# First MLP of a two-layer gated Mamba kernel: gates broadcast by DMA, silu as one ScalarE function, steps in a new order

## The chip, the cores and the metric

One Trainium2 chip (trn2), one core. The time is the device time of the core in microseconds, the median of several runs. Engines are named TensorE (PE in the rows; PEld is its weight load), VectorE (DVE), ScalarE (ACT), GpSimd (POOL) and SyncE (SP), which issues all DMAs.

## The reference

Input x is 4 x 256 x 256. Two layers follow each other; each has a gated cross branch and a gated MLP, added to x with gains tanh(g):

```
for layer in 0, 1:
    y = mamba(ctx) * silu(layernorm(x))          # selective scan, 256 channels, 16 states
    x = x + tanh(g_xattn[layer]) * y
    h = layernorm(x)
    x = x + tanh(g_ffn[layer]) * mlp(layer, h)

mlp 0:  scores = sigmoid(h @ gate_w.T); the best 2 of 8 experts, scores normalised to sum 1
        sum over experts e of  gate_e * (silu(h @ w1_e.T) * (h @ w3_e.T)) @ w2_e.T
        plus a shared expert of the same shape with gate 1; 176 hidden units each
mlp 1:  (gelu_tanh(h @ G.T) * (h @ U.T)) @ D.T, 2048 hidden units, weights unpacked from 4-bit codes
```

## The kernel before

The 1024 tokens are halves of 512 (HT). Each layer does each half once, so there are four scans (phases 0 to 3, 16 states each: scan steps s0 to s63) and four MLP passes (k = 1 to 4; passes 1 and 2 are the first MLP). Phase 1 runs beside pass 1, phase 2 beside the end of pass 1 and pass 2, phase 3 beside the end of pass 2 and pass 3.

Every engine runs its own instructions in order; semaphores tie them together. The order is written out by hand in ORDER (lines 115 to 178): each word is a step, each engine walks through the words and does its part of the step, if it has one. `up1.3 tanh1.3 mul1.3 cb1.3 down1.3` are the steps of tile 3 in pass 1; `s20.0 s20.1` are scan step 20 for the two halves of the channels; x is the normalisation and routing ahead of a pass, z, p, c, i and lead the preparation of a scan, gate its end, post the end of a pass, deq, unpack and split the second MLP's weights.

A scan step: VectorE makes dBu (L1057) from a row of B (Bs) and runs the recurrence (L1064) on dA, which ScalarE makes with exp (L759) one step ahead; each half waits for the scan of the step before. GpSimd multiplies by the row of C (L922), and TensorE adds the product into Y (L541), two steps behind. SP fetches rows of B and C, broadcast to 128 partitions, from a scratch in HBM (`spread`, L407 to L415), two steps ahead, into rings of 3 buffers.

A tile of the first MLP (1584 hidden units: 8 experts of 176 and the shared expert, 13 tiles of 128 with the last of 48) goes through these steps:

- up (L606): TensorE makes h1 and h3 in two PSUM banks of 512 columns. All users of these two banks (up, gate, the scan's preparation) take them by turns; `passing` (L462) makes the next user wait for the reader of the last.
- tanh (L848): ScalarE writes tanh(h1/2) to thf (L859). thf is one buffer, so this waits for the act of the tile before.
- mul (L1149): VectorE makes (tanh + 1) * h1 (L1156) and then that times h3 (L1160). The factor 2 is taken back by halving the gain.
- cb: TensorE broadcasts the tile's gates with a matmul of the owner matrix (64 x 128, which expert a row belongs to) with cT (L642), ScalarE copies the bank to cbs (L869), GpSimd multiplies thf by cbs into act (L954). The gates are kept as a high and a low part, rows 0 and 32 on, made at x step 4 (L825 on ScalarE, L1115 on VectorE).
- down (L645): TensorE multiplies act by w2 into DN (L666), placed one or two tiles later in ORDER.

The first VectorE pass and the wait for its bank:

```
nc.vector.scalar_tensor_tensor(thf[0:r, :], thf[0:r, :], 1.0, up1[0:r, :],
                               ALU.add, ALU.mult).then_inc(s1_done, 1)
...
    h1, h3 = (s1_done, fi + 1), (s2_done, fi + 1)
```

ScalarE uses tanh and exp, silu (conv, and the gate of z at L804), softplus (L741) and gelu (L861). Where the function's table isn't the active one, the compiler puts a table load ahead of the activation; it has the activation's line in the rows.

Of the kernel before, what the change touches and what calls it, by code (L numbers as in the profile page):

```python
# [115 lines left out]
i0.0 i0.1 c0.0 c0.1 i1.0 i1.1 p0.0 p0.1 z0.0 c1.0 z0.1 z0.2 z0.3 c1.1 p0.2 lead0 s0.0 s0.1 p1.0 s1.0 p1.1 s1.1  # L116
   s2.0 p1.2 s2.1 s3.0 s3.1 s4.0 s4.1 i2.0 s5.0 s5.1 c2.0 i2.1 s6.0 s6.1 s7.0 s7.1 c2.1 i3.0 s8.0 s8.1 s9.0 s9.1
   c3.0 i3.1 s10.0 s10.1 s11.0 s11.1 c3.1 s12.0 s12.1 s13.0 s13.1 s14.0 s14.1 s15.0 s15.1 lead1 gate0.0 gate0.1
   gate0.2 gate0.3 s16.0 x1.0 s16.1 x1.1 s17.0 s17.1 x1.2 s18.0 x1.3
up1.0 tanh1.0 mul1.0 x1.4 s18.1 cb1.0 s19.0 s19.1 z1.0 z1.1  # L120
# [34 lines left out]
up3.9 tanh3.9 s59.1 s60.0 mul3.9 s60.1 split37  # L155
up3.10 tanh3.10 down3.8 down3.9 unpack11 s61.0 mul3.10 deq11 split38
up3.11 tanh3.11 down3.10 s61.1 down3.11 mul3.11 split39 s62.0 s62.1 s63.0 s63.1
up3.12 tanh3.12 gate3.0 mul3.12 split40
up3.13 tanh3.13 gate3.1 mul3.13 split41 gate3.2 gate3.3
# [11 lines left out]
up4.9 tanh4.9 down4.8 mul4.9 split53 dsplit4.9
up4.10 tanh4.10 mul4.10 split54 down4.9 dsplit4.10
up4.11 tanh4.11 mul4.11 down4.10 split55 dsplit4.11
up4.12 tanh4.12 mul4.12 split56 down4.11 dsplit4.12
up4.13 tanh4.13 down4.12 mul4.13 split57 dsplit4.13
# [39 lines left out]
def banks_of(order):  # L215
# [1067 lines left out]
```

## Time and profile before

| what | value |
|---|---|
| median of 3 runs | 553.77 us (552.37 to 554.07) |
| profiled execution, its time | 551.88 us |
| its span, first to last instruction | 550.1 us |
| TensorE busy | 504.1 us, 92% of the span |
| VectorE busy | 399.4 us, 73% |
| ScalarE busy | 294.8 us, 54% |
| GpSimd busy | 296.7 us, 54% |
| DMA | 40.61 MB, mean 74 GB/s |

A share of busy time is an average over stretches with different limits. A wait is put down to what ended last before it. Idle time of an engine that does not bound costs nothing by itself.

### The profile page before, as it was taken

How to read it: one execution, taken by the hardware profiler on the slowest of the kernel's cores; microseconds unless marked ns; L12 is line 12 of the kernel's file. 1: busy time of each engine (PE TensorE's matmuls, PEld its weight loads, DVE VectorE, ACT ScalarE, POOL GpSimd, SP SyncE). 2: the span in 40 equal slices, each digit the busy share in tenths (PEclk: the TensorE clock that was granted, in tenths of full speed). 3: DMA queues.
4: the chain of work that ended last, by engine and by line, in shares of the span. 5: the costliest groups of instructions: out<-in, count | busy, mean ns of one | idle time of the engine just before them, and what ended most of it. 6: DMA issues, size and time to landing. Idle time of an engine off the chain costs nothing. (4 is left out here: it accounts for less than half of the span.)

```text
span 550.1 us, 5021 instructions
## 1 busy us (share of the span) xinstructions
PE 504.1 (92%) x1418; PEld 258.8 (47%) x1418; DVE 399.4 (73%) x512; ACT 294.8 (54%) x476; POOL 296.7 (54%) x271
## 2 busy tenths in 40 slices
PE   5969999559999999998999999998998999999995
PEld 2323444144444444443433443345555655688883
DVE  3459787788988789995976698698797974343442
ACT  3596777253337544433346353445788953455542
POOL 0135565475856466761756285684575783245541
PEclk9777999959999999997999999898999999999999
DMA  7900000221313324130233322132435300000001
GB/s 209 364 22 1 2 0 20 95 95 48 106 57 114 122 73 138 53 120 19 71 80 104 95 88 105 56 96 58 108 96 141 117 1 1 19 20 0 1 1 38
DMA packets 25755, 40.61 MB, mean 74 GB/s; under 512 B 4392, under 2 KB 10200, under 8 KB 25728
## 3 DMA queue, kind: packets, MB, share of 16 engines
q1 hardware_dynamic: 25728, 40.30, 24.0%
q8 instruction: 11, 0.18, 0.1%
q14 instruction: 16, 0.13, 0.1%
HBM read 39.04 MB, written 1.25 MB: 73 GB/s over the span
## 5 line engine op out<-in xcount | busy, mean ns | idle before, releaser
L922 POOL TENSOR_TENSOR hC<-hs,Cs 128x512 f32<-128x512 f32 x128 | 184.2, 1456 | 76.9 <-DVE hs L1064 47.5
L1064 DVE TENSOR_TENSOR_SCAN hs<-dA,dBu 128x512 f32<-128x512 f32 x128 | 151.4, 1213 | 20.1 <-ACT dA L759 14.7
L541 PE MATMUL Y<-hC,id_sb 128*128 128x512 f32 x256 | 122.4, 605 | 2.2 <-POOL hC L922 2.0
L759 ACT ACTIVATE dA<-delta,nA 128x510 f32<-128x510 f32 x128 | 86.5, 686 | 67.3 <-DVE hs L1064 66.9
L621 PE MATMUL PB<-early,w_sb 128*128 128x512 f32 (+1 forms) x208 | 101.2, 632 | 3.1 <-DVE xT L1108 1.3
L625 PE MATMUL PB<-xT,wr 128*128 128x512 f32 x384 | 99.2, 407 | 4.1 <-ACT thf L861 2.9
L625 PEld LDWEIGHTS PB<-xT,wr 128*128 128x128 f32 x384 | 72.2, 190 | 26.6 <-issue 6.8
L666 PE MATMUL DN<-act_t,w_sb 128*128 128x512 f32 (+1 forms) x168 | 78.6, 596 | 0.1
L541 PEld LDWEIGHTS Y<-hC,id_sb 128*128 128x128 f32 x256 | 46.9, 191 | 61.9 <-issue 51.4
L954 POOL TENSOR_TENSOR act_t<-thf,cbs 128x512 f32<-128x512 f32 (+1 forms) x26 | 35.5, 1364 | 65.1 <-ACT cbs L869 60.1
L1057 DVE TENSOR_TENSOR dBu<-du,Bs 128x1024 f32<-128x1024 f32 x48 | 70.2, 1462 | 0.1
L621 PEld LDWEIGHTS PB<-early,w_sb 128*128 128x128 f32 (+1 forms) x208 | 39.3, 196 | 54.0 <-issue 47.4
L934 POOL TENSOR_TENSOR wr<-wG,wr 128x256 fp32r<-128x256 f32 x32 | 27.1, 847 | 65.2 <-ACT wr L837 65.2
L666 PEld LDWEIGHTS DN<-act_t,w_sb 128*128 128x128 f32 (+1 forms) x168 | 31.3, 189 | 35.7 <-issue 33.7
L1164 DVE TENSOR_TENSOR act_t<-thf,PB 128x512 f32<-128x512 f32 x32 | 21.9, 685 | 27.9 <-PE PB L625 16.5
L869 ACT ACTIVATE cbs<-PB 128x512 f32<-128x512 f32 (+1 forms) x26 | 15.5, 596 | 40.6 <-PE PB L642 40.6
L859 ACT ACTIVATE thf<-PB 128x512 f32<-128x512 f32 (+1 forms) x26 | 15.4, 593 | 37.3 <-PE PB L621 23.1
L1146 DVE TENSOR_TENSOR low_high<-act_t,low_high 128x512 fp32r<-128x512 f32 x16 | 17.3, 1079 | 24.2 <-ACT low_high L846 24.1
L1156 DVE SCALAR_TENSOR_TENSOR thf<-thf,PB 128x512 f32<-128x512 f32 (+1 forms) x26 | 17.6, 675 | 21.8 <-ACT thf L859 21.6
L861 ACT ACTIVATE thf<-PB 128x512 f32<-128x512 f32 x32 | 19.2, 599 | 23.9 <-PE PB L625 23.8
L669 PE MATMUL DN<-low_high 128*128 128x512 f32 x96 | 24.8, 393 | 2.0 <-DVE low_high L1146 2.0
L1160 DVE TENSOR_TENSOR thf<-thf,PB 128x512 f32<-128x512 f32 (+1 forms) x26 | 17.9, 687 | 6.6 <-PE PB L621 5.0
(132 smaller groups left out, 524.4 us busy)
## 6 DMA issues: line engine op xcount, KB each, us to landing
Bs<-rows SPq DMA_DIRECT2D x48, 256.0 KB, 3.6
Cs<-rows SPq DMA_DIRECT2D x48, 256.0 KB, 3.3
w_sb<-in_w1T SPq DMA_DIRECT2D x1, 1584.0 KB, 11.6
w_sb<-in_w3T SPq DMA_DIRECT2D x1, 1584.0 KB, 15.0
w_sb<-in_w2T SPq DMA_DIRECT2D x1, 1536.0 KB, 18.3
x_sb<-in_x SPq DMA_DIRECT2D x1, 1024.0 KB, 8.1
pk<-in_pkG SPq DMA_DIRECT2D x4, 256.0 KB, 2.8
qs<-in_scG SPq DMA_DIRECT2D x32, 32.0 KB, 2.0
```

Of the source, the lines that this page charges most:

```text
L541: nc.tensor.matmul(Y[j][:, :], id_sb[:, :], hC[:, j, s % RC, :], start=False, stop=(n == DS - 1)).then_inc(y_done[j], 1)
L621: mm = nc.tensor.matmul(bank[0:rows, :], w13_sb[:, 2 * which + hk, t * P:t * P + rows], xF[:, k % 2, hk, :], start=(hk == 0), stop=(hk == 1))
L625: mm = nc.tensor.matmul(bank[0:rows, :], wr[:, fi % RW, w, 2 * which + hk, 0:rows], xT[:, k % 2, v, hk, :], start=(hk == 0 and n == 0), st ...
L666: mm = nc.tensor.matmul(DN[hm][:, :], w, act_t[0:rows, fi % 2, :], start=(t == 0), stop=(t == last))
L669: mm = nc.tensor.matmul(DN[hm][:, :], vr[:, w, hm * P:(hm + 1) * P], a_parts[v], start=(t == 0 and n == 0), stop=(t == last and n == 2))
L759: nc.scalar.activation(dA[j][:, :].rearrange("p (b l) -> p b l", b=HB)[:, :, 1:L], delta[:, ph % 2, j, :].rearrange("p (b l) -> p b l", b= ...
L922: nc.gpsimd.tensor_tensor(hC[:, j, s % RC, :], hs[:, s % RH, j, :], Cs[:, s % RBC, :], ALU.mult).then_inc(hc_ready, 1)
L934: ins = nc.gpsimd.tensor_tensor(wr[:, fi % RW, 1, a, :], src, wr[:, fi % RW, 0, a, :].bitcast(F32), ALU.subtract)
L954: nc.gpsimd.tensor_tensor(act_t[0:r, fi % 2, :], thf[0:r, :], cbs[0:r, :], ALU.mult).then_inc(act0_ready, 1)
L1057: nc.vector.tensor_tensor(dBu[:, s % RU, :, :], du[:, ph % 2, :, :], row.unsqueeze(1).broadcast_to([P, NJ, HT]), ALU.mult).then_inc(dBu_re ...
L1064: nc.vector.tensor_tensor_scan(hs[:, s % RH, j, :], dA[j][:, :], dBu[:, s % RU, j, :], 0.0, ALU.mult, ALU.add).then_inc(h_ready, 1)
L1164: nc.vector.tensor_tensor(act_t[:, fi % 2, :], thf[:, :], up3[:, :], ALU.mult).then_inc(act1_ready, 1)
```

## The change

It touches passes 1 and 2 (the first MLP) and ORDER.

- Tiles 0 to 10 hold the eight routed experts (11 x 128 = 8 x 176 rows), tiles 11 and 12 the shared one. GT = 11 is the number of gated tiles.
- The owner matrix, its load and copy, the gate matmul and the copy of its bank are gone. The gates are transposed to cT (8 x 512, no low part), copied by ScalarE, written by SP to the scratch in HBM (`write_gates`) and broadcast from there by SP to the rows of each tile (`load_gates`: one DMA for each expert in the tile, 18 for the 11 tiles), into a ring of RG = 3 buffers. Three tiles are loaded at x step 4; the load of tile t+3 stands at cb of tile t and waits for that tile's act.
- ScalarE writes silu(h1) to thf; VectorE's mul has one pass, thf times h3. For tiles 11 and 12 it writes act itself and GpSimd does nothing. h1's bank is free after the silu. The gain is not halved.
- ORDER is relaid: mostly down steps, scan steps and z and gate steps change places by a few words. Of the start, z0 moves ahead of p0 and conv, and p1.0 ahead of s0; lead1 moves behind gate0.

Core of the diff:

```diff
+def experts_of(g):
+    lo = g % GT * P
+    return [(e, max(e * FE, lo) - lo, min((e + 1) * FE, lo + P) - lo)
+            for e in range(lo // FE, (lo + P - 1) // FE + 1)]
+def gate_fills(g):
+    return sum(len(experts_of(q)) for q in range(g % RG, g + 1, RG))
...
-up1.1 tanh1.1 mul1.1 cb1.1
-up1.2 tanh1.2 s20.0 down1.0 s20.1 s21.0 s21.1 mul1.2 cb1.2 s22.0 down1.1
-up1.3 s22.1 s23.0 tanh1.3 down1.2 s23.1 mul1.3 cb1.3
+up1.1 tanh1.1 s19.0 down1.0 s19.1 z1.0 mul1.1 z1.1 cb1.1
+up1.2 tanh1.2 s20.0 s20.1 mul1.2 cb1.2
+up1.3 s21.0 tanh1.3 s21.1 s22.0 s22.1 z1.2 down1.1 down1.2 s23.0 s23.1 mul1.3 cb1.3
...
-up3.6 down3.5 s57.0 s57.1 tanh3.6 z3.3 unpack10 s58.0 s58.1 mul3.6 split34
-up3.7 down3.6 deq10 tanh3.7 mul3.7 split35
+up3.6 tanh3.6 s57.0 unpack10 s57.1 s58.0 mul3.6 split34
+up3.7 down3.6 deq10 tanh3.7 mul3.7 split35 z3.3 s58.1
...
-            keys.append((first_tile(at[0]) + at[1], "gate"))
...
-        c2 = sb("c2", [P, NT, SELK])
-        cT = sb("cT", [SELK, 2, HT], F32R)
+        c2 = sb("c2", [P, NT, E])
+        cT = sb("cT", [E, HT])
-        cbs = sb("cbs", [P, HT])
+        cbs = sb("cbs", [P, RG, HT])
...
-            sp.dma_start(owner_f, owner).then_inc(ld_m, 16)
...
+            def write_gates(k):
+                sp.wait_ge(cT_ready, k)
+                sp.dma_start(rows[0, (k - 1) * E:k * E, :], cT[:, :]).then_inc(gates_written, 16)
+            def load_gates(g):
+                sp.wait_ge(gates_written, 16 * (g // GT + 1))
+                if g >= RG:
+                    sp.wait_ge(act0_ready, first_tile((g - RG) // GT + 1) + (g - RG) % GT + 1)
+                for e, a, b in experts_of(g):
+                    row = g // GT * E + e
+                    sp.dma_start(cbs[a:b, g % RG, :], rows[0, row:row + 1, :].broadcast_to([b - a, HT])).then_inc(g_filled[g % RG], 16)
...
+                elif what == "pre" and at[1] == 4:
+                    write_gates(at[0])
+                    for t in range(RG):
+                        load_gates((at[0] - 1) * GT + t)
+                elif what == "cb" and at[1] + RG < GT:
+                    load_gates((at[0] - 1) * GT + at[1] + RG)
...
-                    h1, h3 = (s1_done, fi + 1), (s2_done, fi + 1)
+                    h1, h3 = (th_ready, fi + 1), (s2_done, (k - 1) * GT + t + 1) if t < GT else (act0_ready, fi + 1)
...
-                nc.tensor.matmul(passing((fi, "gate"), cbs_ready, fi + 1)[0:rows, :], owner_r[:, t * P:t * P + rows],
-                                 cT[:, k % 2, :], start=True, stop=True).then_inc(cb_ready, 1)
...
-                    nc.scalar.activation(cT[:, k % 2, :], PB[bank_of[k, "c"]][0:SELK, :], ACT.Copy).then_inc(chi_ready, 1)
+                    if k > 1:
+                        act.wait_ge(gates_written, 16 * (k - 1))
+                    nc.scalar.activation(cT[:, :], PB[bank_of[k, "c"]][0:E, :], ACT.Copy).then_inc(cT_ready, 1)
...
-                    nc.scalar.activation(thf[0:rows, :], up1[0:rows, :], ACT.Tanh, scale=0.5).then_inc(th_ready, 1)
+                    nc.scalar.activation(thf[0:rows, :], up1[0:rows, :], ACT.Silu).then_inc(th_ready, 1)
...
-                nc.scalar.activation(cbs[0:rows, :], PB[bank_of[fi, "gate"]][0:rows, :], ACT.Copy).then_inc(cbs_ready, 1)
...
-                pool.wait_ge(cbs_ready, fi + 1)
-                pool.wait_ge(s2_done, fi + 1)
+                pool.wait_ge(g_filled[g % RG], 16 * gate_fills(g))
+                pool.wait_ge(s2_done, g + 1)
-                nc.gpsimd.tensor_tensor(act_t[0:r, fi % 2, :], thf[0:r, :], cbs[0:r, :], ALU.mult).then_inc(act0_ready, 1)
+                nc.gpsimd.tensor_tensor(act_t[:, fi % 2, :], thf[:, :], cbs[:, g % RG, :], ALU.mult).then_inc(act0_ready, 1)
...
-            link(nc.vector.tensor_scalar(tg[:, 2:3], tg[:, 2:3], 0.5, None, ALU.mult))
...
-                    nc.vector.scalar_tensor_tensor(thf[0:r, :], thf[0:r, :], 1.0, up1[0:r, :],
-                                                   ALU.add, ALU.mult).then_inc(s1_done, 1)
                     dve.wait_ge(h3_ready, fi + 1)
-                    dve.wait_ge(s1_done, fi + 1)
-                    nc.vector.tensor_tensor(thf[0:r, :], thf[0:r, :], up3[0:r, :], ALU.mult).then_inc(s2_done, 1)
+                    if t < GT:
+                        nc.vector.tensor_tensor(thf[:, :], thf[:, :], up3[:, :], ALU.mult).then_inc(s2_done, 1)
+                    else:
+                        dve.wait_ge(dn_done, fi - 1)
+                        nc.vector.tensor_tensor(act_t[0:r, fi % 2, :], thf[0:r, :], up3[0:r, :], ALU.mult).then_inc(act0_ready, 1)
```

## Rows read from the trace of the kernel before

**Rows 1.** The page's busy time of each engine over the whole span.

```profile
PE 504.1 (92%) x1418; PEld 258.8 (47%) x1418; DVE 399.4 (73%) x512; ACT 294.8 (54%) x476; POOL 296.7 (54%) x271
```

**Rows 2.** Stretches: length, busy (count) of PE, PEld, DVE, ACT, POOL; PEclk, DMA share, GB/s.

```profile
121.00:346.00 225.00, 218.32 (x520) 93.25 (x521) 187.81 (x244) 99.59 (x157) 132.26 (x101) 0.97 0.28 88
...
200.00:250.00 50.00, 48.11 (x135) 21.14 (x134) 46.72 (x59) 20.23 (x35) 34.34 (x26) 1.00 0.30 100
```

**Rows 3.** TensorE's waits from 121 to 346 us: us in total, times, longest.

```profile
PE PB L603 <- DVE thf L1156: 0.9, 1, 0.9
...
PE PB L502 <- DVE thf L1156: 0.7, 1, 0.7
...
PE PB L596 <- DVE thf L1156: 0.7, 1, 0.7
```

**Rows 4.** TensorE in order of time, around one gate matmul (L642).

```profile
198.22 0.50 PE L642 MATMUL PB<-cT,low_high 64*128 64x512 f32 x1
198.65 3.70 PE L541 MATMUL Y<-hC,id_sb 128*128 128x512 f32 x8
```

**Rows 5.** ScalarE's table loads and gate copies by line, whole span.

```profile
L759 ACT ACT_TABLE_LOAD x17 | 21.8, 1283 | 0.3
...
L869 ACT ACTIVATE cbs<-PB 128x512 f32<-128x512 f32 (+1 forms) x26 | 15.5, 596 | 40.6 <-PE PB L642 40.6
...
L861 ACT ACT_TABLE_LOAD x10 | 12.8, 1283 | 0.2
...
L719 ACT ACT_TABLE_LOAD x6 | 7.7, 1283 | 0.1
...
L741 ACT ACT_TABLE_LOAD x4 | 5.1, 1283 | 0.1
...
L804 ACT ACT_TABLE_LOAD x3 | 3.8, 1283 | 0.1
L859 ACT ACT_TABLE_LOAD x2 | 2.6, 1283 | 2.1 <-POOL act_t L954 2.1
...
L698 ACT ACT_TABLE_LOAD x1 | 1.3, 1283 | 0.7 <-PEq L1272 0.7
```

**Rows 6.** VectorE's pass (tanh + 1) * h1 in the page's groups of instructions.

```profile
L1156 DVE SCALAR_TENSOR_TENSOR thf<-thf,PB 128x512 f32<-128x512 f32 (+1 forms) x26 | 17.6, 675 | 21.8 <-ACT thf L859 21.6
```

**Rows 7.** ScalarE in order of time in the second MLP, 412 to 421 us.

```profile
412.71 1.28 ACT L804 ACT_TABLE_LOAD   x1
...
415.60 1.28 ACT L759 ACT_TABLE_LOAD   x1
...
418.44 0.40 ACT L837 ACTIVATE wr<-w_sb 128x256 fp32r<-128x256 f32 x1
418.86 1.28 ACT L861 ACT_TABLE_LOAD   x1
420.15 0.60 ACT L861 ACTIVATE thf<-PB 128x512 f32<-128x512 f32 x1
```

**Rows 8.** TensorE's waits for gelu (L861), whole span: total, times, longest.

```profile
PE PB L625 <- ACT thf L861: 2.9, 2, 2.6
```

**Rows 9.** DMA issues: count, KB each, median us from issue to landing.

```profile
Bs<-rows SPq DMA_DIRECT2D x48, 256.0 KB, 3.6
...
rows<-sp_q SPq DMA_DIRECT2D x3, 64.0 KB, 1.6
```

**Rows 10.** ScalarE in order of time: cT and the first gate copy of each pass.

```profile
127.47 0.59 ACT L825 ACTIVATE cT<-PB 64x512 fp32r<-64x512 f32 x1 [2.07 <-PE PB L603]
...
131.33 0.60 ACT L869 ACTIVATE cbs<-PB 128x512 f32<-128x512 f32 x1 [0.58 <-PE PB L642]
...
249.67 0.59 ACT L825 ACTIVATE cT<-PB 64x512 fp32r<-64x512 f32 x1 [2.35 <-PE PB L603]
...
251.81 0.60 ACT L869 ACTIVATE cbs<-PB 128x512 f32<-128x512 f32 x1 [1.55 <-PE PB L642]
```

**Rows 11.** TensorE's waits before 121 us: total, times, longest.

```profile
PE PB L522 <- ACT Cs L749: 2.6, 1, 2.6
```

More of the change, by code:

```diff
@@ L44 @@
 SELK = 64
+GT = E * FE // P
+RG = 3
 QC = 512
@@ L115 @@
 ORDER = """
[L116 to L120, printed above, removed]
-up1.1 tanh1.1 mul1.1 cb1.1
@@ L155 @@
[L155 to L159, printed above, removed]
+i0.0 i0.1 c0.0 c0.1 i1.0 i1.1 z0.0 p0.0 p0.1 z0.1 z0.2 c1.0 c1.1 p0.2 z0.3 lead0 p1.0 s0.0 s0.1 s1.0 p1.1 s1.1
+   s2.0 p1.2 s2.1 s3.0 s3.1 s4.0 s4.1 i2.0 s5.0 s5.1 c2.0 s6.0 s6.1 i2.1 s7.0 s7.1 c2.1 s8.0 s8.1 i3.0 s9.0 s9.1
+   c3.0 i3.1 s10.0 s10.1 s11.0 s11.1 c3.1 s12.0 s12.1 s13.0 s13.1 s14.0 s14.1 s15.0 s15.1 gate0.0 gate0.1
+   gate0.2 gate0.3 lead1 s16.0 x1.0 s16.1 x1.1 s17.0 s17.1 x1.2 s18.0 x1.3
@@ new lines @@
+up1.0 tanh1.0 mul1.0 x1.4 s18.1 cb1.0
+up1.1 tanh1.1 s19.0 down1.0 s19.1 z1.0 mul1.1 z1.1 cb1.1
+up1.2 tanh1.2 s20.0 s20.1 mul1.2 cb1.2
+up1.3 s21.0 tanh1.3 s21.1 s22.0 s22.1 z1.2 down1.1 down1.2 s23.0 s23.1 mul1.3 cb1.3
+up1.4 tanh1.4 unpack0 s24.0 s24.1 p2.0 mul1.4 cb1.4 s25.0 s25.1
+up1.5 tanh1.5 s26.0 s26.1 mul1.5 p2.1 down1.3 down1.4 deq0 cb1.5
+up1.6 s27.0 tanh1.6 s27.1 mul1.6 cb1.6
+up1.7 tanh1.7 z1.3 down1.5 s28.0 s28.1 mul1.7 cb1.7 p2.2 s29.0
+up1.8 tanh1.8 s29.1 s30.0 down1.6 down1.7 unpack1 mul1.8 deq1 cb1.8
@@ new lines @@
+up1.9 s30.1 s31.0 s31.1 down1.8 tanh1.9 lead2 mul1.9 cb1.9
+up1.10 tanh1.10 gate1.0 s32.0 down1.9 s32.1 s33.0 mul1.10 cb1.10 gate1.1 s33.1 gate1.2
+up1.11 gate1.3 tanh1.11 mul1.11 down1.10 x2.0 s34.0 s34.1 s35.0 s35.1 down1.11 x2.1
+up1.12 tanh1.12 s36.0 s36.1 s37.0 x2.2 mul1.12 unpack2 s37.1 x2.3
+up2.0 tanh2.0 mul2.0 x2.4 down1.12 cb2.0 post1.0 s38.0 s38.1 post1.1
+up2.1 tanh2.1 mul2.1 cb2.1 s39.0 s39.1
+up2.2 tanh2.2 s40.0 down2.0 down2.1 mul2.2 cb2.2 deq2
+up2.3 tanh2.3 down2.2 s40.1 s41.0 unpack4 mul2.3 cb2.3 z2.0 z2.1
@@ new lines @@
+up2.4 tanh2.4 mul2.4 p3.0 cb2.4 z2.2 down2.3 deq4
+up2.5 tanh2.5 s41.1 s42.0 mul2.5 cb2.5 p3.1 s42.1
+up2.6 tanh2.6 s43.0 mul2.6 unpack3 down2.4 down2.5 deq3 cb2.6
+up2.7 tanh2.7 s43.1 p3.2 down2.6 z2.3 mul2.7 cb2.7
+up2.8 s44.0 s44.1 down2.7 s45.0 tanh2.8 s45.1 mul2.8 cb2.8 s46.0 s46.1 s47.0 s47.1
+up2.9 tanh2.9 lead3 gate2.0 mul2.9 cb2.9
+up2.10 s48.0 gate2.1 tanh2.10 down2.8 s48.1 mul2.10 down2.9 s49.0 s49.1 gate2.2 cb2.10
+up2.11 tanh2.11 gate2.3 mul2.11 x3.0 s50.0 s50.1 x3.1 split26 down2.10
@@ L170 @@
 up4.8 down4.7 tanh4.8 mul4.8 split52 dsplit4.8
[L171 to L175, printed above, removed]
+up4.9 down4.8 tanh4.9 mul4.9 split53 dsplit4.9
+up4.10 tanh4.10 mul4.10 down4.9 split54 dsplit4.10
+up4.11 tanh4.11 down4.10 mul4.11 split55 dsplit4.11
+up4.12 tanh4.12 mul4.12 down4.11 split56 dsplit4.12
@@ L359, in flamingo_kernel @@
         rows_written = sem("rows_written")
+        gates_written = sem("gates_written")
+        g_filled = [sem(f"g_filled{n}") for n in range(RG)]
         b_filled, c_filled = [sem(f"b_filled{n}") for n in range(RBC)], [sem(f"c_filled{n}") for n in range(RBC)]
@@ L456, in _ @@
             sp.wait_ge(rows_written, 16 * (PH - 1))
+            sp.wait_ge(gates_written, 32)
         @block.tensor
@@ L689, in _ @@
             work = {"inp": inp, "conv": conv, "prep": prep, "lead": lead, "scan": scan, "gate": gate, "pre": pre, "up": up,
-                    "cb": cb, "down": down, "post": post}
+                    "down": down, "post": post}
             for what, *at in order:
@@ L887, in unpack @@
                 nc.scalar.activation(pb[:, :].bitcast(U8), pk[:, :].bitcast(U8)[:, ::4], ACT.Copy).then_inc(pb_ready, 1)
-            work = {"inp": inp, "conv": conv, "prep": prep, "lead": lead, "scan": scan, "z": z, "pre": pre, "split": split, "tanh": tanh, "cb": cb, "unpack": unpack,
+            work = {"inp": inp, "conv": conv, "prep": prep, "lead": lead, "scan": scan, "z": z, "pre": pre, "split": split, "tanh": tanh, "unpack": unpack,
                     "dsplit": dsplit, "post": post}
@@ L1111, in pre @@
                     route(k)
-                elif st == 4:
-                    dve.wait_ge(chi_ready, k)
-                    low = cT[32:SELK, k % 2, :]
-                    nc.vector.tensor_tensor(low, PB[bank_of[k, "c"]][32:SELK, :], low.bitcast(F32), ALU.subtract).then_inc(cT_ready, 1)
             def route(k):
+                if k == 1:
+                    dve.wait_ge(ld_m, N_M)
                 dve.wait_ge(er_ready, k)
```

93 lines of the change are left out of this document (27 added, 66 removed).

## The prediction

> **What bounds the kernel now.** I read four views in this order. The busy table first: TensorE is busy for 504.1 us, 92% of the span, ahead of VectorE's 73% [rows 1]. Then the busy time by stretch. All that the change rewrites runs from 121 us (up of tile 1.0) to 346 us. There TensorE is busy for 218.32 of 225 us, VectorE for 187.81 and ScalarE for 99.59 [rows 2]. So TensorE bounds this stretch, ScalarE has 125 us free, and VectorE comes close: 46.72 of 50 us between 200 and 250 us. Third, what TensorE waits for inside the stretch: it waits little, and three of the waits are for the VectorE pass that the change removes (0.9, 0.7 and 0.7 us at L603, L502 and L596, all on L1156) [rows 3]. Fourth, TensorE's order of time around one gate matmul: it starts at 198.22 and the next at 198.65, so a gate matmul occupies the full engine for 0.43 us, though its own row says 0.50 [rows 4]. That 0.43 is the unit of the gain.
>
> **Gate matmuls go.** 26 of them (13 tiles, two passes over the first MLP), each 0.43 us of the bounding engine: 26 x 0.43 = **-11.2 us**. With them go 26 ScalarE copies, 15.5 us [rows 5], the owner matrix and VectorE's low half of the gates.
>
> **The first VectorE pass goes.** The bank of h1 is released by the silu and no longer by L1156, so the three TensorE waits above go: 0.9 + 0.7 + 0.7 = **-2.3 us**. The rest of the pass, 26 x 0.675 us = 17.6 us [rows 6], lies beside TensorE's work and is worth nothing directly. It does make VectorE less close to a bound.
>
> **Silu instead of tanh: table loads.** Tanh and exp share a table, silu and exp do not: 26 tanh tiles between exps have only 2 loads on their line, gelu in the second MLP has 10, the silu of conv 6 [rows 5]. If I walk through ScalarE's steps in the order of before and count a load wherever the table changes (exp and tanh; silu; softplus; gelu), I get 43 loads, line by line those of the trace: 17 on L759, 10 on L861, 6 at conv, 4 on L741, 3 on L804, 2 on L859 and one on the very first activation [rows 5]. The same walk over the new order gives 91: silu has 25 more on its tiles and one less at a z step (it follows a silu), exp has 24 more. That is 24 added pairs, 48 x 1.283 = 61.6 us on ScalarE, less the 15.5 us of copies. Its work in the stretch becomes about 146 us of some 212, still below TensorE's 207. So the loads cost only what they delay.
>
> What does a pair delay? The stretch shows no such pair, so I take the nearest rows, gelu and exp by turns in the second MLP. A load runs flush between its neighbours: the copy from 418.44 lasts 0.40, the load starts at 418.86, the gelu behind it at 420.15 [rows 7], so a switch is 1.30 us and not more. Over these 10 pairs TensorE waited for gelu twice, 2.9 us together [rows 8], 0.29 us for a pair. The long one, 2.6 us, came where three loads (412.71, 415.60, 418.86) followed within 8 us [rows 7]. Ends: nothing, as for eight of the ten pairs, and 2.6 us for every pair. I take 0.29, the mean of the nearest rows: 24 x 0.29 = **+7.0 us**. What is late next is exp behind silu, hence VectorE's recurrence scan, then GpSimd's product and TensorE's sum. The sums run two steps behind the scans, which is the cover; if it is gone, a pair shows up to its second load.
>
> The Trainium skill (ScalarE: Activation LUTs, What ACT_TABLE_LOAD costs) puts a switch at about 1.28 us for the load plus a drain of about 1.38 us, 2.66 in all, and its rules for kernel authors say to do all of one set before switching. This change does the opposite. By that figure the added switches would be an estimated 128 us. The trace shows the first part and no drain beside it; the third rival works out what a dearer switch would do.
>
> **Gates by DMA.** A pass adds one write of the 8 gate rows and 18 broadcasts (1 or 2 a tile, 11 tiles). The write should land like the rows of B and C, 1.6 us, the broadcast like Bs, 3.6 us [rows 9]. From the start of the copy of cT that makes 0.6 + 1.6 + 3.6 = 5.8 us to the first gate. Now it is 131.33 + 0.60 - 127.47 = 4.5 us in the first pass and 251.81 + 0.60 - 249.67 = 2.7 us in the second [rows 10]. The first gates come 1.3 and 3.1 us later, 4.4 in all. In the first pass TensorE has the next tile's up ahead of the first down; in the second the last down and the transposes of post. Between 0 and 4.4 I take **+1.0 us**, near the low end because of that cover. All later gates are asked for three tiles ahead. The load of tile t+3 makes SP wait for GpSimd's act of tile t, and behind that stand the spreads of Bs and Cs for two scan steps later. GpSimd does its products in the same order, so the spread leaves no later than that act, and a 3.6 us landing fits into two steps. Cost nothing; without that cover a scan waits up to 3.6 us. The DMA engines are at 0.28 in the stretch [rows 2], and 22 x 256 KB more in 212 us are hidden.
>
> **Shared-expert tiles.** Four tiles lose GpSimd's product, as VectorE writes act directly. GpSimd is no bound; nothing.
>
> **Relaid order.** lead1 only moves past gate steps in which its engines have nothing. At the start, z steps and conv change places; the nearest wait there is 2.6 us, TensorE for the copy of C [rows 11]. Late, z3.3 moves one tile back, which could dissolve or make again the 2.6 us wait of rows 8. Nothing, with 2.6 us either way for each.
>
> **The sum:** -11.2 - 2.3 + 7.0 + 1.0 = **-5.5 us**. The profiled execution took 551.88 us (span 550.1 and 1.8 around it), 0.3% under the median 553.77. So 546.4 on its own scale, **548.3** against the median, 1.0% faster. About 0.3% (1.7 us) is what a measurement of this kernel can tell from no change.
>
> **Rivals.** *The switches become the step (slower).* Place: silu of a tile, queued with two loads between the exps of one scan step, in stretches like 200 to 250 us, where VectorE has only 3.3 us of 50 to spare [rows 2] and cannot wait for exp. With x us lost for each pair the change is -13.5 + 1.0 + 24x: it turns at x = 0.52 and is slower by over 0.3% from 0.59. If the whole second load shows, x = 1.28 and the time is 553.8 + 18.2 = 572; at half of it, 0.64, 557. For it: the 2.6 us wait. Against it: eight of ten pairs cost nothing, and the removed pass leaves VectorE about 0.68 us a tile. Chance 0.20.
>
> *The saving is taken up elsewhere (no change).* With TensorE relieved, VectorE's scans end last around 200 to 250 us, the late first gates count in full (4.4) and a pair costs about 0.38: -13.5 + 4.4 + 9.1 = 0, so 553.8. For it: VectorE's 93% there; against: 150 to 250 us loses VectorE work too. Chance 0.14.
>
> *A switch is twice as dear (much slower).* If each cost 2 x 1.30 us, ScalarE would have 99.6 - 14 + 48 x 2.6 = 210 us of work in 212 and would bound the stretch; the added 1.3 us a switch, 62 us, would all show: 553.8 - 12.5 + 62 = about 603. The Trainium skill's page named above is the reason to list it. The load's row excludes it nearly: chance 0.03. That no loads come at all is excluded by the 6 and 3 loads that silu has now.
>
> **Range and chances.** Faster by over 0.3%: 0.63, within: 0.14, slower: 0.23. With switches and first gates at nothing the time is 553.8 - 13.5 = 540.3; a part of the order's 2.6 us lowers that to 539. At the upper end the range takes in the first rival up to x = 0.70: -12.5 + 16.8 = +4.3, 558. Beyond lie some 0.14 above and 0.05 below. The forecast's own range is 539 to 552.
>
> **What would show it.** 91 table loads of 1.283 us; no matmul on cT; ScalarE near 341 us busy, TensorE near 493; TensorE's waits for thf or hC in the first MLP at 7 us or less. Wrong: TensorE idle by over 20 us between the first up and 335 us, exp ending VectorE's waits there, or the second MLP starting no earlier than now.

## The result, and the profile after

The changed kernel takes 529.93 us (median; 527.20 to 530.35), the kernel before 553.07 in the same session: a ratio of 0.9573 [0.9532, 0.9614], 4.3% faster. The forecast was 1.0%, and its range ended at 539. Run again beside other kernels (e11 below), the change came to 0.9574 [0.9553, 0.9596]. The profiled run took 530.35 us with a span of 528.6.

The page's busy time, against [rows 1]:

```profile
PE 485.2 (92%) x1392; PEld 253.8 (48%) x1392; DVE 380.3 (72%) x478; ACT 343.2 (65%) x498; POOL 298.4 (56%) x267
```

ScalarE has 48 us more work and TensorE 19 us less, and the time followed TensorE: 504.1 - 485.2 = 18.9 of the 21.5 us by which the span is shorter. The forecast had ScalarE near 341 us and TensorE near 493. ScalarE came as counted; TensorE came 8 us lower, so more than the gate matmuls had gone from it. The same two stretches as in [rows 2] (busy of PE, PEld, DVE, ACT, POOL, then granted clock, DMA share, GB/s):

```profile
121.00:346.00 225.00, 216.95 (x540) 95.81 (x539) 182.50 (x227) 157.59 (x195) 147.85 (x108) 0.98 0.40 117
200.00:250.00 50.00, 47.92 (x143) 22.34 (x142) 40.51 (x54) 33.00 (x45) 27.95 (x23) 1.00 0.33 104
```

VectorE has 9.5 us of 50 to spare in the second stretch and had 3.3. ScalarE's groups by line, against [rows 5]; silu of the tiles is L885, exp L783, gelu L887:

```profile
L783 ACT ACT_TABLE_LOAD x43 | 55.2, 1283 | 0.8
L885 ACT ACT_TABLE_LOAD x25 | 32.1, 1283 | 19.4 <-POOL act_t L972 19.0
L887 ACT ACTIVATE thf<-PB 128x512 f32<-128x512 f32 x32 | 19.1, 598 | 20.6 <-PE PB L657 20.5
...
L885 ACT ACTIVATE thf<-PB 128x512 f32<-128x512 f32 (+1 forms) x26 | 15.5, 596 | 5.5 <-PE PB L653 5.2
...
L887 ACT ACT_TABLE_LOAD x10 | 12.8, 1283 | 0.2
```

With 6, 4, 2 and 1 on four other lines these are the 91 loads of the forecast. The 19.0 us ahead of the loads on L885 are ScalarE's wait for thf to come free, not a price of the load. ScalarE in order of time around two tiles:

```profile
198.68 0.69 ACT L783 ACTIVATE dA<-delta,nA 128x510 f32<-128x510 f32 x1 [4.73 <-DVE hs L1070]
199.39 1.28 ACT L885 ACT_TABLE_LOAD   x1
200.68 0.60 ACT L885 ACTIVATE thf<-PB 128x512 f32<-128x512 f32 x1
201.30 1.28 ACT L783 ACT_TABLE_LOAD   x1
202.59 1.30 ACT L783 ACTIVATE dA<-delta,nA 128x510 f32<-128x510 f32 x2
205.01 1.28 ACT L885 ACT_TABLE_LOAD   x1 [1.11 <-POOL act_t L972]
```

A load starts 0.02 us after its neighbour ends and the function 0.01 after the load. One exp ahead of the pair from 199.39 on, ScalarE had stood idle for 4.73 us, waiting for VectorE's scan: it runs ahead of VectorE here, and such room can cover a pair. How much it covers, e3 and e8 measure below. What does get late is small: from 121 to 346 us VectorE's scans waited for exp 3.0 us in six waits, where it was 0.4 in one before. The waits of TensorE from the first up on (us in total, times, longest), against [rows 3] and [rows 8]:

```profile
PE PB L534 <- ACT thf L885: 2.8, 2, 2.0
PE DN L693 <- DVE low_high L1149: 2.0, 1, 2.0
PE DN L705 <- ACT zt L897: 1.6, 1, 1.6
PE PB L653 <- DVE x_sb L1104: 1.4, 2, 0.8
...
PE DN L690 <- POOL act_t L972: 0.6, 1, 0.6
PE PB L653 <- DVE xT L1114: 0.6, 1, 0.6
PE PB L657 <- ACT thf L887: 0.4, 1, 0.4
```

The three waits on the first pass are gone, the wait for gelu went from 2.9 to 0.4, and a new one for silu has come (L534, 2.8). The first down waits 0.6 us for the first act: that is all that TensorE shows of the gates' way through HBM. GpSimd waits for the gates only twice, for the first ones of each pass (2.45 and 10.20 us). Before, it waited 60.1 us in all for the copies of the gate bank (L869), 5.85 of it for the first ones of the second pass. From its list of waits after:

```profile
POOL act_t L972 <- DMA cbs<-rows: 12.7, 2, 10.2
```

From the start of the first up (121.00 us before, 119.89 after) to the transposes of post of the second pass (374.81 and 355.76) the stretch went from 253.8 to 235.9 us. TensorE's busy time in it fell from 244.2 to 226.3; its idle time is 9.6 us in both. So nothing is gained by fewer waits in sum; the busy time itself is shorter. The missing gate matmuls explain some 13 us of it, as worked out below. The rest, some 5 us, is mostly matmuls that ran slowly before: the same 208 matmuls of the ups are busy for 96.7 us (L653) where it was 101.2 (L621). One such place of before, in TensorE's order of time:

```profile
252.95 1.97 PE L681 MATMUL DN<-id_sb,zt 128*128 128x128 f32 x8 [1.18 <-ACT zt L879]
254.71 5.63 PE L621 MATMUL PB<-early,w_sb 128*128 128x512 f32 x8
260.27 0.50 PE L642 MATMUL PB<-cT,low_high 64*128 64x512 f32 x1
```

The granted clock in the stretch of the 5.63 us (the last three figures are clock, DMA share, GB/s; 0.50 is the level of 1.2 GHz):

```profile
253.00:259.50 6.50, 6.50 (x15) 3.77 (x16) 4.46 (x5) 1.52 (x4) 1.76 (x2) 0.55 0.11 38
```

The same place after the change:

```profile
244.02 1.98 PE L573 MATMUL Y<-hC,id_sb 128*128 128x512 f32 x4
245.84 1.04 PE L705 MATMUL DN<-id_sb,zt 128*128 128x128 f32 x8
246.72 3.60 PE L653 MATMUL PB<-early,w_sb 128*128 128x512 f32 x8
```

The new order puts a scan sum (L573) between the last down and the transposes, so that zt is ready. There is no wait, and the up behind it runs at the full clock: 3.60 us, not 5.63. Behind a wait of 1.18 us, 2.96 us more had been lost: 0.93 at the transposes (1.97 for 1.04) and 2.03 at the up.

### The profile page after: what moved, and what is told of

It is laid out like the page before. It is cut to its first block and busy times, and to the rows that moved or that the text cites. A ratio compares the mean times of both kernels' runs of the same rounds, so it can differ in the third digit from the quotient of the medians.

```text
span 528.6 us, 4980 instructions
## 1 busy us (share of the span) xinstructions
PE 485.2 (92%) x1392; PEld 253.8 (48%) x1392; DVE 380.3 (72%) x478; ACT 343.2 (65%) x498; POOL 298.4 (56%) x267
## 3 DMA queue, kind: packets, MB, share of 16 engines
HBM read 44.38 MB, written 1.28 MB: 86 GB/s over the span
## 5 line engine op out<-in xcount | busy, mean ns | idle before, releaser
L573 PE MATMUL Y<-hC,id_sb 128*128 128x512 f32 x256 | 122.3, 604 | 2.2 <-POOL hC L940 2.0
L783 ACT ACTIVATE dA<-delta,nA 128x510 f32<-128x510 f32 x128 | 86.2, 686 | 53.8 <-DVE hs L1070 53.2
L653 PE MATMUL PB<-early,w_sb 128*128 128x512 f32 (+1 forms) x208 | 96.7, 608 | 2.4 <-DVE x_sb L1104 1.4
L573 PEld LDWEIGHTS Y<-hC,id_sb 128*128 128x128 f32 x256 | 47.2, 191 | 62.6 <-issue 53.5
L1063 DVE TENSOR_TENSOR dBu<-du,Bs 128x1024 f32<-128x1024 f32 x48 | 67.1, 1399 | 3.2 <-DMA Bs<-rows 3.1
L653 PEld LDWEIGHTS PB<-early,w_sb 128*128 128x128 f32 (+1 forms) x208 | 38.8, 190 | 53.6 <-issue 47.3
L783 ACT ACT_TABLE_LOAD x43 | 55.2, 1283 | 0.8
L972 POOL TENSOR_TENSOR act_t<-thf,cbs 128x512 f32<-128x512 f32 x22 | 37.9, 1724 | 25.1 <-DMA cbs<-rows 12.7
L885 ACT ACT_TABLE_LOAD x25 | 32.1, 1283 | 19.4 <-POOL act_t L972 19.0
L1160 DVE TENSOR_TENSOR thf<-thf,PB 128x512 f32<-128x512 f32 x22 | 15.0, 680 | 24.9 <-ACT thf L885 13.1
L887 ACT ACTIVATE thf<-PB 128x512 f32<-128x512 f32 x32 | 19.1, 598 | 20.6 <-PE PB L657 20.5
L863 ACT ACTIVATE wr<-wG 128x256 fp32r<-128x256 f32 x32 | 13.2, 412 | 13.7 <-PE PB L657 13.7
```

The source lines that it names most:

```text
L573: nc.tensor.matmul(Y[j][:, :], id_sb[:, :], hC[:, j, s % RC, :], start=False, stop=(n == DS - 1)).then_inc(y_done[j], 1)
L653: mm = nc.tensor.matmul(bank[0:rows, :], w13_sb[:, 2 * which + hk, t * P:t * P + rows], xF[:, k % 2, hk, :], start=(hk == 0), stop=(hk == 1))
L783: nc.scalar.activation(dA[j][:, :].rearrange("p (b l) -> p b l", b=HB)[:, :, 1:L], delta[:, ph % 2, j, :].rearrange("p (b l) -> p b l", b= ...
L885: nc.scalar.activation(thf[0:rows, :], up1[0:rows, :], ACT.Silu).then_inc(th_ready, 1)
L972: nc.gpsimd.tensor_tensor(act_t[:, fi % 2, :], thf[:, :], cbs[:, g % RG, :], ALU.mult).then_inc(act0_ready, 1)
L1063: nc.vector.tensor_tensor(dBu[:, s % RU, :, :], du[:, ph % 2, :, :], row.unsqueeze(1).broadcast_to([P, NJ, HT]), ALU.mult).then_inc(dBu_re ...
```

## The experiments

Ratios are to the kernel before on the same chip, with 95% intervals; 0.01 is 5.5 us.

### The three parts, each with and without the others

The change is three edits: gates (matmul or DMA), activation (tanh with two VectorE passes, or silu with one) and order. Where only one order fits, the gate steps of tiles 11 and 12 are put in or taken out. With tanh go the halved gain and the release of h1's bank by VectorE's first pass, as before; with silu they go as in the change.

```diff
 e1_order_alone     kernel before, new ORDER, and in it
-mul1.11 ... mul1.12 ... mul2.11 ... mul2.12
+mul1.11 cb1.11 ... mul1.12 cb1.12 ... mul2.11 cb2.11 ... mul2.12 cb2.12
 e2_old_order       kernel after, old ORDER without those four cb
 e4_gates_only      kernel after, but
-nc.scalar.activation(thf[0:rows, :], up1[0:rows, :], ACT.Silu)
+nc.scalar.activation(thf[0:rows, :], up1[0:rows, :], ACT.Tanh, scale=0.5)
+nc.vector.scalar_tensor_tensor(thf[0:r, :], thf[0:r, :], 1.0, up1[0:r, :], ALU.add, ALU.mult).then_inc(s1_done, 1)
...
 e10_gates_old_order  e4 in the old ORDER
 e5_silu_alone      kernel before with silu and one VectorE pass
 e7_silu_new_order  e5 in the new ORDER
 e11_change_again   the change
```

> The kernel before in the new order, with the four gate steps of the shared tiles put in behind their mul: tanh, two VectorE passes, gates by matmul. Order theory (the relaid order gave what the forecast took at nothing: half-rate stretches gone 4.8, the wait at the z step of the last scan 2.4, the start 1.1): some 8 us under the kernel before, about 545. Slack theory (the order only follows; VectorE's dropped pass gave the rest): within 2 us of the kernel before. The forecast's price of switches (7 us) would leave 15 us for the order: about 538.

> The change (gates by DMA, silu, one VectorE pass) in the order of before, without the gate steps of the shared tiles. Order theory: the gates alone, 13 us under the kernel before, about 540. Slack theory: nearly all of the gain, about 532. The forecast's price of switches: gates less 7 us, about 547.

> The changed kernel with silu undone: tanh and both VectorE passes, gates by DMA, the new order. Order theory: the pass lies beside TensorE's work, so as the changed kernel, 527 to 533. Slack theory: the pass comes back with its 17.6 us on VectorE, about 538. The forecast's price of switches: 523 to 526.

> Gates by DMA alone in the old order: tanh, both passes, no owner matmul and no copies. Additive theory (gates 15, whatever the order): about 539. If the new order only gave what it gave beside matmul gates, and silu costs 3.6 in the old order as well: 534. The forecast's gates (11.2 less 1.0 late): 544.

> The kernel before with silu and one VectorE pass alone: old order, gates by matmul, 48 added loads. Switch-price theory (the forecast's 7 us stand, the dropped pass gives about 3): some 4 us above the kernel before, about 558. Slack theory (loads are covered, the pass gives more): 2 to 8 us below, 546 to 552.

> Silu and one VectorE pass, gates by matmul, in the new order: the eighth corner of order, gates and silu. Blocked-copy theory: silu costs about as much as in the old order, 7 us above the order alone, 549 to 550. If the price belongs to the order and not to the copies: 3 to 4 above the order alone, as between gates alone and the whole change, 546.

> The changed kernel again, beside the others on one chip: ratio to before 0.954 to 0.961 as on record. If silu is a net loss in this order it stays above the 0.951 of gates by DMA with tanh and both passes; if that difference was chance, it meets it.

Measured:

| | old order | new order |
|---|---|---|
| tanh, matmul gates | 1 (before) | e1 0.9782 [0.9762, 0.9802] |
| silu, matmul gates | e5 1.0126 [1.0107, 1.0146] | e7 0.9771 [0.9749, 0.9793] |
| tanh, DMA gates | e10 0.9757 [0.9731, 0.9783] | **e4 0.9508 [0.9491, 0.9525]** |
| silu, DMA gates | e2 0.9679 [0.9657, 0.9701] | e11 0.9574 [0.9553, 0.9596] |

Read along the rows, the order is worth 12.1, 19.7, 13.8 and 5.8 us; it is never nothing. Read down, the gates are worth 13.4 and 24.8 us in the old order, 15.2 and 10.9 in the new one. Silu costs 7.0 us alone and 3.7 with everything else in place; with only one of the other two it costs nothing (-0.6) or gains 4.3. So the parts don't add up in every sequence; why the gates are worth 24.8 us beside silu in the old order, and why silu gains 4.3 beside DMA gates there, is open. By the sequence order, gates, silu: -12.1 - 15.2 + 3.7 = -23.6 us, the whole change.

Of the expectations, e10 met its additive theory and e4 the range of its order theory (527 to 533), at the low end, but 3.7 us under the change, which that theory had it meet. e11 stayed above e4 by more than the intervals, so silu is a net loss there. The others met none of theirs: e1 and e2 came out between two theories, e5 3 us dearer than the dearer one, e7 4 us faster than the faster one.

The pages show what the order changed. The first line is e1's, against [rows 1]; the second is e4's, which has the gates by DMA as well:

```profile
PE 497.0 (92%) x1418; PEld 257.1 (48%) x1418; DVE 404.7 (75%) x512; ACT 294.9 (55%) x476; POOL 295.2 (55%) x271
PE 484.6 (92%) x1392; PEld 252.9 (48%) x1392; DVE 394.8 (75%) x505; ACT 282.0 (54%) x450; POOL 299.3 (57%) x267
```

In e1 TensorE runs the same 1418 matmuls as before in 497.0 us, not 504.1. That is 7.1 of the 10.2 us by which its span is shorter (539.9 us); the other 3.1 are idle time. The mean granted clock of the profiled run rose from 0.952 to 0.965.

e4, the gates and the order without silu, is the fastest kernel with a right result: 527.56 us, 0.7% under the change.

### What the table loads cost

```diff
 e3_no_loads: kernel after, but
-nc.scalar.activation(thf[0:rows, :], up1[0:rows, :], ACT.Silu).then_inc(th_ready, 1)
+nc.scalar.activation(thf[0:rows, :], up1[0:rows, :], ACT.Tanh, scale=0.5).then_inc(th_ready, 1)
 e8_second_pair: kernel after, and behind each tile's silu
+nc.scalar.activation(spare[:, 2 * fi:2 * fi + 1], tg[:, 0:1], ACT.Exp)
+nc.scalar.activation(spare[:, 2 * fi + 1:2 * fi + 2], tg[:, 0:1], ACT.Silu)
```

> The changed kernel with tanh(h1/2) in place of silu and still one VectorE pass, so h1 itself is left out of the product: all added table loads gone (43 instead of 91), everything else as in the changed kernel. Order theory and slack theory: loads cost at most the 2.8 us that TensorE waits for thf, so 527 to 530. The forecast's price: 7 us less, about 523.

> The changed kernel with a one-column exp and a one-column silu behind the silu of each of the 26 tiles: 52 more loads and 52 short activations. Constant-price theory (0.28 us for a pair): 7 to 10 us above the changed kernel, about 540. Slack theory (the first pair used up the cover): each pair shows most of its 2.6 us and the two short activations, 40 to 70 us above, 570 to 600.

Measured: e3 0.9451 [0.9433, 0.9469], 524.44 us, under what the theory that the loads are free had allowed. That theory, formed from the equal idle times above, falls. 0.9574 - 0.9451 = 0.0123: the 48 loads cost 6.8 us (give or take 1.6), 0.28 for a pair. And e4 less e3, 0.0057, prices the VectorE pass: 3.2 us (give or take 1.4). 6.8 - 3.2 = 3.6 is silu's net cost, as the table has it. By the pages, e3's span is 6.4 us shorter than the change's (522.2 against 528.6): TensorE is idle for 39.7 us in place of 43.4 and busy for 482.5 in place of 485.2. So the loads cost some 3.7 us of waits and 2.7 of slower matmuls. All this is measured in the new order with DMA gates.

e8 was 1.0373 [1.0344, 1.0402], 44 us over the change for 26 more pairs: 1.7 us each, six times the price of the first. Two of its views, ScalarE's groups by line, and the busy time (PE, PEld, DVE, ACT, POOL) from the first up to post of the second pass:

```profile
L784 ACT ACT_TABLE_LOAD x43 | 55.2, 1283 | 0.5
L887 ACT ACT_TABLE_LOAD x26 | 33.4, 1283 | 0.5
L888 ACT ACT_TABLE_LOAD x26 | 33.4, 1283 | 0.1
```

```profile
118.80:397.52 278.72, 243.08 (x561) 104.43 (x562) 192.24 (x240) 240.14 (x310) 154.94 (x115) 0.92 0.35 100
```

ScalarE has 240 us of work there, more than the 236 us in which the change is done with this stretch. Over the change, the added work is 52 loads and 52 short activations of 0.2 us, 77 us in all, and 44 us of it show. So the 1.7 us hold the two short activations too, and even here part was covered: the first 24 pairs, 62 us of loads, were nearly all covered, the next 26 less than half.

### What a gate matmul costs

```diff
 e9_gate_twice: kernel before, the gate matmul issued twice into the same bank
+nc.tensor.matmul(gate_bank[0:rows, :], owner_r[:, t * P:t * P + rows], cT[:, k % 2, :], start=True, stop=True)
```

> The kernel before with each gate matmul issued twice into the same bank. Engine-time theory, 0.43 us from start to start: 26 x 0.43 = 11 us above the kernel before, about 566. If the 0.09 us gap ahead of a gate matmul counts as well: 13.4, about 568. If what the removal gave was the turn of the bank and the copy behind it, not the engine's time: 5 us or less above.

Measured: 1.0072 [1.0046, 1.0097], 4.0 us for 26 more, 0.15 each. That is what the third theory expected, that the gain of the gates is the turn of the bank and the copy and not the engine's time. In its trace the next work starts 0.66 us after the first of the two, where it was 0.43 after a single one [rows 4]:

```profile
212.44 0.49 PE L643 MATMUL PB<-cT,low_high 64*128 64x512 f32 x1
212.78 0.39 PE L645 MATMUL PB<-cT,low_high 64*128 64x512 f32 x1
213.10 3.27 PE L541 MATMUL Y<-hC,id_sb 128*128 128x512 f32 x7
```

The second one adds 0.23 us there, about half of what a single one takes. So a doubled gate matmul does not price a single one, and e9 alone does not decide between the theories. What the single one costs is in the trace of before, from the start of the downs ahead of it to the start of the sum behind it:

```profile
207.34 1.88 PE L666 MATMUL DN<-act_t,w_sb 128*128 128x512 f32 x4
209.15 0.50 PE L642 MATMUL PB<-cT,low_high 64*128 64x512 f32 x1
209.57 2.84 PE L541 MATMUL Y<-hC,id_sb 128*128 128x512 f32 x6
```

209.57 - 207.34 = 2.23 us. Four downs take 4 x 0.43 = 1.72 (after the change a run of eight, from 204.22 to 207.65, takes 0.429 each). The rest, 0.51 to 0.52 us, is the gate matmul: it starts 0.09 later than a down would. Twenty of the 26 stand like this, without a wait on either side. 26 x 0.515 = 13.4.

The turn of the bank and the copy would show as idle time of TensorE. In the new order the gates take busy time away and no idle time: from e1 to e4 497.0 - 484.6 = 12.4 us busy, with 42.9 and 41.8 us idle; from e7 to the change 497.7 - 485.2 = 12.5, with 42.1 and 43.4. So it is the engine's time there. In the old order e10 gained 13.4 us, give or take 1.4, but its profiled run, at 543.81 us against a median of 539.60, shows only 9.6 us less busy time than before. That 13.4 stands twice is in part chance, as the same step is worth 10.9 to 24.8 us beside other parts.

### Who does the gate copies

```diff
 e6_copies_on_vector: e5 (old order, silu), and the copy of the gate bank moved from ScalarE to VectorE
-nc.scalar.activation(cbs[0:rows, :], PB[bank_of[fi, "gate"]][0:rows, :], ACT.Copy).then_inc(cbs_ready, 1)
+nc.vector.tensor_copy(cbs[0:rows, :], PB[bank_of[fi, "gate"]][0:rows, :]).then_inc(cbs_ready, 1)
```

> The kernel before with silu and one VectorE pass, gates still by matmul, but the 26 copies of the gate bank moved from ScalarE to VectorE, in the place of the dropped pass. Blocked-copy theory (beside matmul gates silu is dear because ScalarE stands at each copy until TensorE reaches the gate matmul, and the loads come on top): silu's 7 us vanish, 549 to 553. Load-price theory (48 loads cost 7 us whatever stands beside them): as silu alone, 558 to 561.

Measured: 1.0250 [1.0229, 1.0271], 567.52 us, 0.0124 or 6.9 us over e5. This tested whether silu costs 7 us alone because its loads hold up the gate copies on ScalarE. The move didn't bring that back: TensorE's waits for the copies came again with VectorE as their engine (3.1 us, the longest 2.3). It is inconclusive on the copies on ScalarE; with VectorE as the place for them the kernel is slower still.

### A mended order that was worse

```diff
 e12_gates_mended: e4, with three mul steps ahead of a scan step
-s23.0 s23.1 mul1.3 ... s40.1 s41.0 unpack4 mul2.3 ... s51.0 s51.1 s52.0 mul2.12
+s23.0 mul1.3 s23.1 ... s40.1 mul2.3 s41.0 unpack4 ... s51.0 s51.1 mul2.12 s52.0
```

> Gates by DMA with tanh and both passes, new order, with mul of tiles 1.3, 2.3 and 2.12 put ahead of one scan half each. The three waits of TensorE for the first pass behind these scans (0.95, 1.19, 2.48 us) and the slow tile behind the last go: 522 to 524, ratio 0.943 to 0.947. If the scans put off then end late instead: 527 as without it.

Measured: 0.9660 [0.9639, 0.9681], 534.78 us, 8 us slower than e4. From the first up to 360 us TensorE's waits for the VectorE pass were 5.0 us in four, the longest 2.5 (e4), and are 4.6 in four, the longest 2.6: the edit moved them. A longer wait came for zt at the end of the second pass. In order of time, with tiles ahead of it and behind it:

```profile
346.88 3.00 PE L657 MATMUL PB<-xT,wr 128*128 128x512 f32 x12
...
360.64 1.97 PE L705 MATMUL DN<-id_sb,zt 128*128 128x128 f32 x8 [3.70 <-ACT zt L897]
362.26 4.42 PE L657 MATMUL PB<-xT,wr 128*128 128x512 f32 x12
```

Behind the wait of 3.70 us twelve matmuls take 4.42 us, where twelve with no wait ahead take 3.00. That accounts for some 5 of the 8 us; where the rest lies is not shown.

### Where the order's 12 us are

Places of the new order, one by one, on the kernel before:

```diff
 e13_start_only: the new ORDER up to the first up; the rest old
 e14_scan38_into_post
-cb2.0 post1.0 post1.1 ... unpack2 s38.0 mul2.1 ... s38.1 s39.0
+cb2.0 post1.0 s38.0 s38.1 post1.1 ... unpack2 mul2.1 ... s39.0
 e15_second_pass_block: the new ORDER from up2.0 to post2.1, s38 as in e14 included, unpack2 as before; the rest old
 e16_z_step_later
-tanh3.6 z3.3 unpack10 s58.0 s58.1 mul3.6 split34 ... mul3.7 split35
+tanh3.6 unpack10 s58.0 mul3.6 split34 ... mul3.7 split35 z3.3 s58.1
 e17_first_pass_block: the new ORDER from up1.0 to up2.0, unpack2 as before; the rest old
 e18_three_places: e13, e15 and e16 together
```

> The kernel before with the new order for its start alone, up to the first up of the first MLP; everything behind it as before. With the whole new order the first up came at 118.33 us of the span (121.00 before) and the end 10.2 us earlier. Theory (the order's gain is spread over places that can be told one by one, and the start is one): 1.5 to 2.7 us faster, 0.995 to 0.997, the first up near 118.3. Rival (the gain belongs to the first MLP alone, and a moved start is taken up there again): within 0.8 us of before, 0.9985 to 1.0015.

> The kernel before with one place moved: scan step 38 between the two halves of post of the first MLP, as the new order has it. Before, TensorE waits near 252 us and the tiles behind that run at the half clock (granted 0.58 from 252 to 260 us, an up of 5.6 us in place of 3.7). Theory (that half rate is a piece of the order's gain): no stretch of 8 us at a granted clock under 0.75 near 252 us and 2 to 4 us faster, 0.992 to 0.996. Rival (the wait or the half rate comes again behind the moved step): within 0.8 us, 0.9985 to 1.0015.

> The kernel before with the new order for the second pass over the first MLP alone (up of tile 2.0 to post of that pass). In the whole new order the stretch from post of the first pass to post of the second was 5.7 us shorter than before (116.2 against 121.9). Theory (the gain lies where the order is laid anew): that stretch 5 to 6.5 us shorter, 0.988 to 0.991 with nothing given back later. Rival (it comes only together with the other blocks, as the steps stand in step with each other): under 2 us, 0.9965 or above.

> The kernel before with one place moved: z step 3.3 of the second MLP one tile later, with the second half of scan step 58, as the new order has it. Before, TensorE waits 2.65 us there for gelu, behind three table loads. Theory (the wait goes, as in the profile of the changed kernel): 1.8 to 2.7 us faster, 0.995 to 0.997. Rival (the three loads fall on the next tile and the wait comes there): within 0.8 us, 0.9985 to 1.0015.

> The kernel before with the new order for the first pass alone (up of tile 1.0 to up of tile 2.0). The start, the second pass and z step 3.3 gave 2.3, 3.2 and 1.2 us each by itself, 6.7 of the 12.1 us of the whole order. Theory (the 5.4 us left lie in the first pass): 4 to 6 us faster, 0.989 to 0.993. Rival (in the profile of the kernel with the new order alone the first pass took as long as before, 132.1 against 132.0 us, so the rest is interplay): within 1 us, 0.998 to 1.002.

> The kernel before with the new order at the three places tried alone: the start, the second pass and z step 3.3. Theory (the places add, and the rest is the first pass): 0.9879, 6 to 7.5 us faster. Rival (the places help each other, because what one gains another gives back when it stands alone): 10 us faster or more, 0.982 or under, near the 0.9782 of the whole order.

Measured:

| place | ratio | us |
|---|---|---|
| e13 start | 0.9958 [0.9936, 0.9980] | -2.3 |
| e14 scan step 38 into post | 0.9971 [0.9955, 0.9988] | -1.6 |
| e15 second pass (with the step of e14) | 0.9942 [0.9921, 0.9964] | -3.2 |
| e16 z step later | 0.9979 [0.9962, 0.9996] | -1.2 |
| e17 first pass | 0.9973 [0.9953, 0.9993] | -1.5 |
| e18 start, second pass, z step | 0.9846 [0.9816, 0.9876] | -8.5 |
| e1 whole order | 0.9782 [0.9762, 0.9802] | -12.1 |

e14 shows the place without the half rate. Its TensorE at the place shown above, after one moved step:

```profile
253.56 1.98 PE L541 MATMUL Y<-hC,id_sb 128*128 128x512 f32 x4
255.38 1.04 PE L681 MATMUL DN<-id_sb,zt 128*128 128x128 f32 x8
256.25 3.60 PE L621 MATMUL PB<-early,w_sb 128*128 128x512 f32 x8
```

The start gave what its theory expected (1.5 to 2.7 us). In e14 the wait and the 5.63 us are gone, 4.1 us in this place (1.18 + 0.93 + 2.03), and the granted clock from 252 to 260 us is 1.00, where it was 0.58. Yet that kernel is only 1.6 us faster (0.7 to 2.5); where the rest went is not shown. e15 gives 3.2 us where 5 to 6.5 were expected, and the z step 1.2 where its wait was 2.65: in its trace TensorE still waits 2.1 us for gelu (2.9 before), so most of the wait came again, as the rival had it. The first pass gives neither the 4 to 6 us of the theory nor nothing, but 1.5.

The three places together give 8.5 us, between the two theories; one by one they give 6.7, and with the first pass 10.0 of the 12.1. The difference lies within the intervals. So the gain is spread over four places of 1 to 3 us each; that they help each other is possible but not shown. What of the last 2 us lies in the rest of the order was not tried.

## Why the prediction was wrong

The forecast was -5.5 us, the change gave -23.6. Step by step, by the sequence order, gates, silu:

- **Relaid order**, "Nothing, with 2.6 us either way for each": this step failed, by 12.1 us. The two places that it named were worth what it said as a bound, 2.3 us for the start and 1.2 for z3.3. What it missed was that the order was also laid anew in both passes, where TensorE's waits look small. It gave those passes no price at all, and it bounded the two places by the length of a wait alone. The wait of 1.18 us ahead of post stands in none of its terms, nor do the matmuls behind a wait, which can run at half the clock. By e1's page 7.1 of 10.2 us are such slower matmuls; by the experiments the start gave 2.3 us, the second pass 3.2, the first 1.5 and z3.3 1.2, and the 2 to 4 us that are left of the 12.1 are not placed.
- **Gate matmuls go**, "each 0.43 us of the bounding engine": under-sized. The unit ran from the start of the gate matmul to the start of the next one [rows 4] and left out the 0.09 us by which it starts late. 26 x 0.515 = 13.4; the gates as a whole measured 13.4 in the old order and 15.2 in the new one, with tanh.
- **Gates by DMA**, +1.0 for late first gates: 0.6 was to be seen, one wait of TensorE for the first act of the first pass. Counted from the first up of its pass, that act came 1.6 us later than before and the one of the second pass 2.1 (1.3 and 3.1 were forecast), and the second was covered. That the broadcasts hide held: a broadcast lands in 3.6 us, as Bs did [rows 9]. One wait of VectorE for a row of B, 3.1 us, is new; with matmul gates in the new order it is there as well (3.0 in e7), and with DMA gates in the old order it is not (e2, e10), so it belongs to the order.
- **The first VectorE pass goes**, -2.3: measured -3.2, give or take 1.4. Its three waits are gone [rows 3]. But the -3.2 belong to the new order, where the pass is waited for at other places (5.0 us in four waits in e4), so that the two figures meet is in part luck.
- **Table loads**, +7.0: measured +6.8, by e3. The count of 91 was exact and the price of 0.29 us a pair came out as 0.28, give or take 0.07. The nearest row, gelu and exp in the second MLP [rows 8], gave the right size; that it met to 0.01 is luck, as it was the mean of one wait of 2.6 us, one of 0.3 and eight of nothing. Nor does the price hold everywhere: for silu as a whole the two terms give +4.7, and it measured +3.7, +7.0, -0.6 and -4.3 beside the four combinations of order and gates.

By those terms: -12.1 for the order, -5.0 for the gates (-15.2 against -11.2 + 1.0) and -1.0 for silu (+3.7 against +4.7) make the 18.1 us that the forecast lacked.

Of the rivals, the switches as the step (x from 0.52) did not come: x is 0.28. e8 shows it with twice as many pairs: ScalarE's work no longer fits into the old length of the stretch, and a further pair costs 1.7 us. The saving was not taken up elsewhere. The dear switch did not come either: the Trainium skill (ScalarE: Activation LUTs, What ACT_TABLE_LOAD costs) has 1.28 us for the load, with which the rows agree (1283 ns), and a drain of 1.38 beside it, which the trace doesn't show: a load and its function follow each other within 0.02 us [rows 7].

## What to carry to other kernels

Before you call a relaid order free, go through every wait of the bounding engine that it could move, and price each wait with the slower matmuls behind it, from the granted clock and the duration of the next tile; behind a wait of 1.2 us here 3 us more were lost, though removing it gave 1.6 in the end. Price a single instruction from the start of the group ahead to the start of the one behind, not from its own start. A table switch costs what its engine's idle time doesn't cover: here 0.28 us a pair while there was room, 1.7 when most of it was used up. Try each part of a joint change with the others in place: here one part, silu, made the result worse.

## What the runs showed of the hardware that was not expected

The granted clock fell after some short waits of TensorE. Two more places of before and one of after, in order of time:

```profile
343.13 0.50 PE L642 MATMUL PB<-cT,low_high 64*128 64x512 f32 x1 [1.12 <-DVE x_sb L1098]
343.79 5.40 PE L621 MATMUL PB<-early,w_sb 128*128 128x512 f32 x8 [0.15 <-DVE x_sb L1098]
...
355.49 3.63 PE L621 MATMUL PB<-early,w_sb 128*48 128x512 f32 x8 [1.30 <-DVE xT L1108]
```

```profile
271.71 3.68 PE L534 MATMUL PB<-u,xp_sb 128*128 128x512 f32 x4 [2.03 <-ACT thf L885]
```

Behind 1.12 us of waiting an up takes 5.40 us (granted clock 0.68 from 343.8 to 349.1 us). Behind 2.03 us four matmuls take 3.68 (0.51 from 271.7 to 275.2), where four at full clock take 1.98. Behind 1.30 us (355.49) an up takes 3.63, the full rate (1.00). So the length of the wait alone doesn't decide. What does was not tested.

A second gate matmul right behind the first costs 0.15 us of time (4.0 / 26), 0.23 in its trace, where the single one, between two other kinds of matmul, costs 0.51. Why was not tested.
